# Two-layer language-model tower on one core: where the SyncE queue announces that the expert weights are loaded

## The chip, the cores and the metric

The kernel runs on one core of one Trainium2 chip. The core has five engines that each work through their own instruction list: TensorE (matrix products into PSUM), VectorE, ScalarE, GpSimd, and SyncE, which in this kernel computes nothing and issues DMAs. Engines meet only in semaphores. The metric is the device time of one execution in microseconds; of several executions the median counts.

## What is computed

The reference looks up 16 x 128 tokens in a table of 256-wide rows and adds four branches one after the other, each on a layer norm of the sum so far. They are a causal linear attention with 16 heads, a scaled 256x256 product, an attention by random features with its relu layers (256 to 1024 to 256), and a mixture of eight experts, of which each token uses one, beside a shared expert. The mixture:

```python
logits = jnp.einsum('td,ed->te', x, router_w)
top_logit = jnp.max(logits, axis=-1)
top_idx = jnp.argmax(logits, axis=-1)
score = jax.nn.sigmoid(top_logit)
xs = x * score[:, None]
g = jnp.einsum('td,edf->etf', xs, expert_gate)
u = jnp.einsum('td,edf->etf', xs, expert_up)
h = jax.nn.silu(g) * u
eo = jnp.einsum('etf,efd->etd', h, expert_down)
moe_out = jnp.einsum('te,etd->td', onehot, eo)
sh = jax.nn.silu(x @ shared_gate) * (x @ shared_up) @ shared_down
return moe_out + sh
```

All is in 32-bit floats; an expert's gate, up and down weights are 1.5 MB together.

## The kernel before

**Two parts.** In the first, sixteen tiles of 128 tokens pass through all branches in a software pipeline: `run_steps` takes a list of (lag, stage) pairs, and each engine has its own list, so the order of an engine's work is written out by hand. Each tile's scaled input and its partial result are stored to memory (`x_rows`, `home_rows`), and its tokens are entered in a list sorted by expert (`sorted_ids`). VectorE then works out a table: which expert each tile of the sorted list belongs to.

The second part is ten rounds of two expert tiles each (`expert_tiles`, once per engine). A whole tile ("W") holds 128 tokens of one expert, a half tile ("H") 64 each of two. The shapes are `["WW", "WW", "WW", "WH", "WW", "WH", "WW", "WH", "WW", "WH"]`. In a round, GpSimd has gathered the tokens by their ids, TensorE transposes them, multiplies by gate and up, ScalarE and VectorE make the gated product, TensorE transposes that and multiplies by down, VectorE adds the home rows, and GpSimd scatters the result to the output. TensorE transposes round i+1's tokens inside round i.

**Weights.** `we` holds eight experts. The first four, the residents (`RESIDENT = 4`), are loaded in the prologue. The other four, the late ones, lie over the weights of the first part and can be loaded only when those were read for the last time. Half tiles take their weights from `half_w`, two places of 1.5 MB laid over the tokens' array `H_S`; a pair is loaded (`load_halves`) for each of the four half tiles.

**SyncE's list around the change.** In the last steps of the pipeline SyncE issues the loads of the first four groups of ids (`ids0` to `ids3`, each by `load_ids`, which reads a row number from the table before each DMA). Before the very first of these it waits for the residents and raises the semaphore `experts_ready` to one (L324, L325). After the pipeline it waits until the first part's weights are read (L353 to L355), then come (L368 to L384): late experts 4 and 5 (`load_late`), ids group 4, late experts 6 and 7, a wait for the landing of 4 and 5 with a count for each in `experts_ready` (`late_is_ready`, L364 to L366), the first pair of half weights, the same for 6 and 7, ids group 5, and then the three other pairs of half weights, each after the half tile before it has been multiplied (`ey_psum`).

**Who reads the count.** TensorE does, in front of each whole tile:

```python
1438                    pe.wait_ge(S["xT_ready"], j + 1)
1439                    if KIND[j] == "W":
1440                        pe.wait_ge(S["experts_ready"], need[s] if i < ALL_BY else E - RESIDENT + 1)
1441                        by_whole(banks_of[s][1], xT[s], expert[s], GATE, F, KD).then_inc(S["eg_psum"], 1)
```

`need` is read from the table: 1 for a resident expert, 2 to 5 for the late ones; from round 6 on it is 5. `experts_ready` starts at zero.

Of the kernel before, what the change touches and what calls it, by code (L numbers as in the profile page):

```python
# [31 lines left out]
def bass_lm_tower(nc, idx, table, w_qk0, w_v0, w_out0, cb, w_qk1, w_v1, w_out1, proj, w_ff1, w_ff2,  # L32
# [12 lines left out]
    E = w_router.shape[2]  # L45
# [12 lines left out]
    RESIDENT = 4  # L58
# [5 lines left out]
    with ExitStack() as ctx:  # L64
# [3 lines left out]
        def sem(name):  # L68
            return ctx.enter_context(nc.semaphore(name))
# [146 lines left out]
        S = {n: sem(n) for n in names}  # L216
        gathered = [sem(f"gathered{t}") for t in range(GATHERS)]
        late_loaded = {e: sem(f"late_loaded{e}") for e in range(RESIDENT, E)}
# [56 lines left out]
        def _(sp):  # L275
# [33 lines left out]
            def load_ids(n):  # L309

                for j in range(IDS_FROM[n], IDS_FROM[n + 1]):
                    m = NUMBER[j]
                    parts = [(0, P, tile_row, m)] if KIND[j] == "W" else [
                        (h * HALF, HALF, half_row, 2 * m + h) for h in range(2)]
                    for at, rows_of, table_of, k in parts:
                        sp.sem_inc(S["unused"], 1)
                        first = sp.value_load(table_of[0:1, k:k + 1], min_val=0, max_val=E * SPAN * P)
                        sp.dma_start(ids[at:at + rows_of, j:j + 1], sorted_ids[bass.ds(first, rows_of), :]
                                     ).then_inc(S[f"ids_loaded{n}"], 16)

            def ids0(t):

                if t == T - 1:
                    sp.wait_ge(S["residents_loaded"], 16 * RESIDENT)  # L324
                    sp.sem_inc(S["experts_ready"], 1)  # L325
                    sp.wait_ge(S["table_ready"], 1)
                    sp.wait_ge(S["ids_scattered"], 16 * T)
                    load_ids(0)
# [11 lines left out]
            def ids3(t):  # L340
# [4 lines left out]

            run_steps([
                (1, ids0), (10, ids3), (4, ids1), (0, x_out), (8, ids2), (2, home_out),
            ])

            def load_late(e):  # L350
                sp.dma_start(we[:, e * EXPERT:(e + 1) * EXPERT], w_experts[e]).then_inc(late_loaded[e], 16)

            for name, count in (("ffn0_psum", T), ("out1_psum", T), ("ff2_psum", 2 * T), ("gate_psum", T), ("up_psum", T),  # L353
                                ("down_psum", T), ("xT_psum", MOE_SLOTS)):
                sp.wait_ge(S[name], count)  # L355
            expert_rows = w_experts.rearrange("e p n -> (e p) n")

            def load_halves(m):
                for h in range(2):
                    sp.sem_inc(S["unused"], 1)  # L360
                    first = sp.value_load(half_expert[0:1, 2 * m + h:2 * m + h + 1], min_val=0, max_val=(E - 1) * P)
                    sp.dma_start(half_w[h], expert_rows[bass.ds(first, P), :]).then_inc(half_loaded[h], 16)

            def late_is_ready(e):  # L364
                sp.wait_ge(late_loaded[e], 16)
                sp.sem_inc(S["experts_ready"], 1)  # L366

            load_late(RESIDENT)  # L368
            load_late(RESIDENT + 1)
            load_ids(4)  # L370
            load_late(RESIDENT + 2)
            load_late(RESIDENT + 3)
            late_is_ready(RESIDENT)
            late_is_ready(RESIDENT + 1)
            sp.wait_ge(S["tile_done"], T)
            sp.wait_ge(S["table_ready"], 2)
            load_halves(0)
            late_is_ready(RESIDENT + 2)
            late_is_ready(RESIDENT + 3)
            load_ids(5)  # L380
            for m in range(1, HALVES // 2):
                before_it = [j for j in range(TILES) if KIND[j] == "H"][m - 1]
                sp.wait_ge(S["ey_psum"], before_it + 1)
                load_halves(m)  # L384
# [1144 lines left out]
```

## Time and profile before

| | us |
|---|---|
| median of three runs | 665.96 (664.78 to 666.53) |
| the execution that was profiled, its own time | 664.78 |
| its span in the profile | 663.0 |
| TensorE busy | 623.6 (94%) |
| VectorE busy | 492.2 (74%) |
| ScalarE busy | 285.8 (43%) |
| GpSimd busy | 254.3 (38%) |

The span runs from the first to the last recorded instruction; the time has 1.8 us more around it. Times in the rows are microseconds from the start of the span. PE is TensorE, PEld its weight loads, DVE VectorE, ACT ScalarE, POOL GpSimd, SP SyncE; a q behind a name is the engine's sequencer. An idle time is put down to what ended it, and "issue" stands where nothing that the profile shows did.

### The profile page before, as it was taken

Reading aid. Unit: us, or ns where it says so; the run is one execution under the profiler, and the core shown is the slowest. Engines: PE = TensorE matmul, PEld = TensorE weight load, DVE = VectorE, ACT = ScalarE, POOL = GpSimd, SP = SyncE. Lnnn points to the kernel's source line nnn. Section 1 sums busy time; section 2 is a strip of 40 time slices with the busy share of each in tenths; the row PEclk is TensorE's granted clock in tenths of the full one; section 3 lists DMA queues with packets and bytes.
Section 4 is the critical chain, followed back from the end, with each engine's and each line's share of the span. In section 5 each row is a group of like instructions: output and inputs, shape, how many; then the busy total and the mean of one; then the engine's idle time right before and its main releaser. Section 6 shows DMA issues by size and latency. Waiting matters only on the chain.

```text
span 663.0 us, 15421 instructions
## 1 busy us (share of the span) xinstructions
PE 623.6 (94%) x5960; PEld 503.1 (76%) x5960; DVE 492.2 (74%) x1171; ACT 285.8 (43%) x687; POOL 254.3 (38%) x405
## 2 busy tenths in 40 slices
PE   5887799999999999999999999999999599999997
PEld 5666688887879897898889898898999455554563
DVE  3898999999999998989898998897657522322222
ACT  2335565564655545464554546455422012212221
POOL 4352235435353442415251442531222233535433
PEclk9997999999999999999999999999999989999999
DMA  7960000000000000000000000000001179263550
GB/s 251 410 283 1 9 10 2 9 11 9 17 3 18 18 10 9 10 9 10 17 3 17 10 9 18 10 10 17 17 17 33 49 253 407 65 226 102 203 216 30
DMA packets 17367, 46.85 MB, mean 71 GB/s; under 512 B 6913, under 2 KB 11536, under 8 KB 14864
## 3 DMA queue, kind: packets, MB, share of 16 engines
q1 hardware_dynamic: 13136, 37.47, 15.0%
q0 software_dynamic: 4160, 8.41, 4.0%
q8 instruction: 48, 0.79, 0.7%
q14 instruction: 23, 0.19, 0.2%
HBM read 40.54 MB, written 6.89 MB: 72 GB/s over the span
## 4 chain that ended last, share of the span: by engine, by line
PE 67%; DVE 19%; issue 6%; ACT 3%; DMA 3%; POOL 1%; another core or an unknown queue 0%; SPq 0%; POOLq 0%; DVEq 0%; ACTq 0%
PE ps L1137 62%; DVE stats L720 3%; PE ps L1142 2%; DVE H_S L779 2%; DVE rdenTA L802 2%; PE ps L1294 1%; DMA sorted_ids<-tokens,slot_u 1%; DVE qf L892 1%; DVE rdenTB L913 1%; DVE qkA L765 1%; DVE mv L721 1%; ACT qkA L698 1%; DVE x L736 1%; DVE H_S L736 1%; DMA H_S<-table,idx_sb 1%
## 5 line engine op out<-in xcount | busy, mean ns | idle before, releaser
L419 POOL TENSOR_TENSOR var_eps<-mv,ln_eps 128x1 f32<-128x1 f32 x112 | 24.6, 220 | 281.4 <-DVE mv L721 278.8
L1137 PE MATMUL ps<-yTC,we 128*128 128x128 f32 x1024 | 123.1, 276 | 0.0
L1137 PEld LDWEIGHTS ps<-yTC,we 128*128 128x128 f32 x1024 | 120.0, 193 | 1.3 <-issue 0.2
L1137 PE MATMUL ps<-we,yTA 128*128 128x256 f32 (+1 forms) x272 | 90.2, 468 | 5.5 <-issue 4.3
L1137 PEld LDWEIGHTS ps<-we,yTA 128*128 128x128 f32 x272 | 50.6, 199 | 27.8 <-issue 23.9
L420 POOL TENSOR_TENSOR rstd<-var_eps,pow_half 128x1 f32<-128x1 f32 x112 | 63.8, 570 | 8.8
L1137 PE MATMUL ps<-we,ffT 128*128 128x256 f32 x256 | 60.8, 380 | 0.0
L1137 PE MATMUL ps<-we,yTB 128*128 128x256 f32 (+1 forms) x176 | 54.9, 441 | 0.0
L1137 PEld LDWEIGHTS ps<-we,ffT 128*128 128x128 f32 x256 | 47.2, 190 | 6.9
L1137 PEld LDWEIGHTS ps<-we,yTB 128*128 128x128 f32 x176 | 32.2, 191 | 13.9 <-issue 11.5
L779 DVE TENSOR_TENSOR H_S<-ps,causal_sb 128x512 f32<-128x512 f32 x64 | 39.9, 677 | 3.0 <-PE ps L1137 3.0
L913 DVE RECIPROCAL rdenTB<-ps 128x256 f32<-128x256 f32 x16 | 28.1, 1753 | 9.6 <-PE ps L1137 9.6
L1137 PEld LDWEIGHTS ps<-yTA,we 128*128 128x128 f32 x256 | 31.0, 196 | 4.7 <-issue 4.5
L1137 PE MATMUL ps<-yTB,we 128*128 128x128 f32 x256 | 32.0, 278 | 2.4 <-ACT yTB L589 2.3
L517 POOL DMA_INDIRECT ffT<-home_rows,ids x20 | 20.5, 1023 | 34.7 <-DMA out<-tmpA,ids 21.7
L1137 PE MATMUL ps<-yTA,we 128*128 128x128 f32 x256 | 33.0, 283 | 0.6 <-ACT yTA L558 0.6
L1137 PEld LDWEIGHTS ps<-yTB,we 128*128 128x128 f32 x256 | 29.8, 192 | 4.0 <-ACT yTB L589 3.3
L1137 PE MATMUL ps<-we,hT 128*128 128x256 f32 x128 | 31.3, 387 | 1.6 <-DVE hT L1086 1.5
L564 ACT ACTIVATE xA<-ps,cols_sb 128x128 f32<-128x128 f32 x64 | 18.2, 368 | 32.0 <-PE ps L1137 32.0
L629 ACT ACTIVATE kf<-kf 128x1024 f32<-128x1024 f32 x16 | 16.9, 1057 | 34.6 <-DVE kf L901 34.6
L720 DVE BATCH_NORM_STATS2 stats<-H_S 128x6 f32<-128x256 f32 x64 | 27.2, 425 | 5.5 <-DMA H_S<-table,idx_sb 3.9
L1127 DVE TENSOR_TENSOR tmpA<-ps,ffT 128x256 f32<-128x256 f32 x10 | 4.2, 425 | 36.0 <-DMA ffT<-home_rows,ids 21.5
(216 smaller groups left out, 1326.3 us busy)
## 6 DMA issues: line engine op xcount, KB each, us to landing
we<-w_experts SPq DMA_DIRECT2D x8, 1536.0 KB, 18.6
H_S<-w_experts SPq DMA_DIRECT2D x8, 1536.0 KB, 8.1
we<-w_ff SPq DMA_DIRECT2D x2, 1024.0 KB
x_rows<-send_x SPq DMA_DIRECT2D x16, 128.0 KB
home_rows<-send_home SPq DMA_DIRECT2D x16, 128.0 KB
rows_sb<-rows SPq DMA_DIRECT2D x1, 1664.0 KB, 6.4
we<-w_qk SPq DMA_DIRECT2D x2, 512.0 KB
we<-w_v SPq DMA_DIRECT2D x2, 256.0 KB
```

Source lines behind the costliest of these rows:

```text
L419: link(pool.tensor_tensor(var_eps[:, k:k + 1], mv[:, k, 1:2], ln_eps[:], ALU.add))
L420: pool.tensor_tensor(rstd[:, k:k + 1], var_eps[:, k:k + 1], pow_half[:], ALU.pow).then_inc(S[f"rstd{k}_ready"], 1)
L517: pool.indirect_dma_start(out=home[s], out_offset=None, in_=home_rows, in_offset=by_id(j), bounds_check=T * P - 1, oob_is_err=False).then_ ...
L564: act.activation(xA[:, c, :], qk0[:, c * P:c * P + P], ACT.Identity, bias=qk0_bias[:, c:c + 1]).then_inc(S["x_ready"], 1)
L629: act.activation(flat(kf[:]), flat(kf[:]), ACT.Exp).then_inc(S["kexp_out"], 1)
L720: link(dve.bn_stats(stats[:, k], src))
L736: return dve.scalar_tensor_tensor(out=dst, in0=buf, scalar=rstd[:, k:k + 1], in1=rest, op0=ALU.mult, op1=ALU.add)
L779: dve.tensor_tensor(S_sb[:, b], by4(sc[b]), causal_sb[:].unsqueeze(1).broadcast_to([P, 4, P]), ALU.mult).then_inc(S["scores_masked"], 1)
L802: dve.reciprocal(rdenTA[:], denA[:]).then_inc(S["rden0_ready"], 1)
L913: dve.reciprocal(rdenTB[:], nd1[:, D:2 * D]).then_inc(S["rden1_ready"], 1)
L1137: return pe.matmul(o, a, b, start=start, stop=stop)
L1142: ins = pe.transpose(dst[:, c * P:(c + 1) * P], src[:, c * P:(c + 1) * P], id_sb[:])
```

## The change

Both edits are in SyncE's list. The wait for the residents and its count leave `ids0`. The waits for the late experts with their counts leave their places around the first pair of half weights, and all five counts now stand in one block behind ids group 5. No DMA is added, taken away or put in another order; only waits and counts move. `load_late` is called in the same place, and the lines of the file behind it shift by up to four.

```diff
             def ids0(t):
 
                 if t == T - 1:
-                    sp.wait_ge(S["residents_loaded"], 16 * RESIDENT)
-                    sp.sem_inc(S["experts_ready"], 1)
                     sp.wait_ge(S["table_ready"], 1)
                     sp.wait_ge(S["ids_scattered"], 16 * T)
                     load_ids(0)
...
+            load_late(RESIDENT)
+            load_late(RESIDENT + 1)
+            load_ids(4)
+            load_late(RESIDENT + 2)
+            load_late(RESIDENT + 3)
+
             expert_rows = w_experts.rearrange("e p n -> (e p) n")
...
-            def late_is_ready(e):
-                sp.wait_ge(late_loaded[e], 16)
-                sp.sem_inc(S["experts_ready"], 1)
-
-            load_late(RESIDENT)
-            load_late(RESIDENT + 1)
-            load_ids(4)
-            load_late(RESIDENT + 2)
-            load_late(RESIDENT + 3)
-            late_is_ready(RESIDENT)
-            late_is_ready(RESIDENT + 1)
             sp.wait_ge(S["tile_done"], T)
             sp.wait_ge(S["table_ready"], 2)
             load_halves(0)
-            late_is_ready(RESIDENT + 2)
-            late_is_ready(RESIDENT + 3)
             load_ids(5)
+            sp.wait_ge(S["residents_loaded"], 16 * RESIDENT)
+            sp.sem_inc(S["experts_ready"], 1)
+            for e in range(RESIDENT, E):
+                sp.wait_ge(late_loaded[e], 16)
+                sp.sem_inc(S["experts_ready"], 1)
             for m in range(1, HALVES // 2):
```

In SyncE's list, at the first pair of half weights (`H_S<-w_experts`) behind the last two late experts (`we<-w_experts`), up to the first load of ids group 5:

```order
 L318 DMA ids<-sorted_ids 128x1
-L351 DMA we<-w_experts 128x3072 x2
-L361 TENSOR_LOAD half_expert [waits late_loaded4,late_loaded5,tile_done,table_ready]
-L361 ISA x2
...
-L317 TENSOR_LOAD tile_row [waits late_loaded6,late_loaded7]
+L349 DMA we<-w_experts 128x3072 x2
+L365 TENSOR_LOAD half_expert [waits tile_done,table_ready]
+L365 ISA x2
...
+L317 TENSOR_LOAD tile_row
 L317 ISA x2
```

The DMAs stand as they stood; the waits for the four late experts are gone from in front of the half weights and of the ids. They come back further down in SyncE's list, behind the last load of ids group 5 and in front of the second pair of half weights, together with the wait for the residents:

```order
 L318 DMA ids<-sorted_ids 64x1
-L361 TENSOR_LOAD half_expert [waits ey_psum]
-L361 ISA x2
...
+L365 TENSOR_LOAD half_expert [waits residents_loaded,late_loaded4,late_loaded5,late_loaded6,late_loaded7,ey_psum]
+L365 ISA x2
```

All five counts of `experts_ready` lie at this point now. TensorE's list is the same in both kernels. This is where it first reads the count, here with the line numbers of before (`yA` are the gathered tokens, `yTA` their transpose):

```order
 L1412 MATMUL ps<-id_sb,yB 128x128 [waits x_loaded1]
 L1412 MATMUL ps<-id_sb,yB 128x128
 L1434 TENSOR_LOAD tile_expert
 L1434 ISA x2
 L1436 TENSOR_LOAD tile_need
 L1436 ISA x2
 L1434 TENSOR_LOAD tile_expert
 L1434 ISA x2
 L1436 TENSOR_LOAD tile_need
 L1436 ISA x2
 L1137 ISA [waits experts_ready,xT_ready]
 L1137 MATMUL ps<-we,yTA 128x512
```

Nothing moved on this engine.

## Rows read from the trace of the kernel before

**Rows 1.** The page: busy time with share, and the chain that ended last.

```profile
PE 623.6 (94%) x5960; PEld 503.1 (76%) x5960; DVE 492.2 (74%) x1171; ACT 285.8 (43%) x687; POOL 254.3 (38%) x405
PE 67%; DVE 19%; issue 6%; ACT 3%; DMA 3%; POOL 1%; another core or an unknown queue 0%; SPq 0%; POOLq 0%; DVEq 0%; ACTq 0%
```

**Rows 2.** Timeline, 526 to 541 us: start, length, engine, line, operation [idle before].

```profile
526.06 0.44 PE L1412 MATMUL ps<-id_sb,yB 128*128 128x128 f32 x2 [0.90 <-DMA yB<-x_rows,ids]
...
529.25 0.50 PEld L1137 LDWEIGHTS ps<-we,yTA 128*128 128x128 f32 x2 [3.00 <-issue]
529.26 6.49 PE L1137 MATMUL ps<-we,yTA 128*128 x8 [2.76 <-issue]
```

**Rows 3.** Windows of the rounds: busy time by engine, granted clock, DMA share.

```profile
core 0: us, PE busy (x) PEld busy (x) DVE busy (x) ACT busy (x) POOL busy (x), PEclk, DMA share, GB/s
544.70:646.20 101.50, 98.58 (x400) 55.54 (x401) 28.09 (x47) 24.03 (x48) 46.09 (x46) 1.00 0.55 205
544.70:557.50 12.80, 12.35 (x44) 7.27 (x44) 3.06 (x5) 3.04 (x6) 5.50 (x6) 1.00 1.00 402
569.80:583.70 13.90, 12.64 (x62) 6.21 (x60) 4.14 (x8) 2.94 (x6) 7.52 (x8) 1.00 0.21 66
583.70:596.00 12.30, 12.11 (x44) 7.41 (x45) 3.18 (x5) 3.04 (x6) 5.12 (x6) 1.00 0.77 290
```

**Rows 4.** By line, start of semaphore instructions: residents' count, weights read, TensorE's wait.

```profile
L325 SPq EVENT_SEMAPHORE  x1: 17/17/17, 513.6 to 513.6; - x1
...
L355 SPq EVENT_SEMAPHORE  x3: 28/28/28, 535.1 to 535.2; - x3
...
L1440 PEldq EVENT_SEMAPHORE  x1: 51/51/51, 529.0 to 529.0; - x1
```

**Rows 5.** Timeline of SyncE's queue, 524 to 567 us.

```profile
524.29 10.73 SPq L318 DMA_DIRECT2D ids<-sorted_ids  x9
535.28 0.81 SPq L351 DMA_DIRECT2D we<-w_experts  x2
536.90 5.36 SPq L318 DMA_DIRECT2D ids<-sorted_ids  x5
542.26 0.72 SPq L351 DMA_DIRECT2D we<-w_experts  x2
547.10 1.14 SPq L362 DMA_DIRECT2D H_S<-w_experts  x2
557.12 8.96 SPq L318 DMA_DIRECT2D ids<-sorted_ids  x8
```

**Rows 6.** By line: the counts for late experts 4, 5 and then 6, 7.

```profile
L366 SPq EVENT_SEMAPHORE  x2: 17/17/17, 543.0 to 545.8; - x2
...
L366 SPq EVENT_SEMAPHORE  x2: 17/17/17, 551.6 to 555.4; - x2
```

**Rows 7.** Landing of the first half pair by its line, and first half matmuls.

```profile
DMA to landing us min/median/max: 12.6/12.6/12.6
...
573.40 3.65 PE L1137 MATMUL ps<-H_S,yTB 128*64 128x512 f32 x16
```

**Rows 8.** The resident loads in the prologue by line: length of an issue in ns.

```profile
L297 SPq DMA_DIRECT2D we<-w_experts x4: 435/449/2914, 19.4 to 23.3; - x4
```

**Rows 9.** Windows of 1 us, columns as in group 3, where the clock changed.

```profile
19.00:20.00 1.00, 1.00 (x9) 1.00 (x9) 1.00 (x3) 0.00 (x0) 0.00 (x0) 0.75 1.10 455
528.00:529.00 1.00, 0.00 (x0) 0.00 (x0) 0.31 (x2) 0.00 (x0) 0.85 (x1) 0.55 0.05 0
534.00:535.00 1.00, 1.00 (x2) 0.36 (x2) 0.39 (x1) 0.00 (x0) 0.00 (x0) 0.54 0.24 66
```

**Rows 10.** Timeline of TensorE in the prologue, where matmuls began again.

```profile
15.95 2.00 PE L1137 MATMUL ps<-qz,qkA 32*128 32x256 f32 x16 [1.99 <-ACT qz L576]
```

## The prediction

> **What bounds the kernel now.** I read the page first, then the tail by windows, then SyncE's own queue. The page gives TensorE 94% busy and the chain that ended last lies 67% on it [rows 1]. The wait that the change moves stands in front of the first expert matmul, so the place to read is where the sixteen token tiles end and the expert rounds begin. There TensorE turns over the gathered tokens of round 0 by 526.5 us, reads four registers and starts the first expert matmul (weights loaded at 529.25) [rows 2]. From there on it is the bound: the stretch from round 1 to round 8, 101.5 us, holds 98.58 us of TensorE work, so 2.9 us of idle time is all that a later start could find to eat in them [rows 3]. Nothing else is near: ScalarE and VectorE are each busy about 3 to 4 us of a round of 12 to 14 us.
>
> What released that first matmul? Three things had to be there: the transposed tokens, the registers, and a count of one in `experts_ready`. SyncE raised that count at 513.6 us [rows 4], more than 15 us before TensorE asked for it. So in the kernel before this wait costs nothing; the matmul came when the registers had been read.
>
> **What the change does, part by part.**
>
> *The signal is moved, not removed.* SyncE runs its list strictly in order. `experts_ready` goes to one only behind everything now written ahead of it: nine id loads (unchanged, 524.3 to 535.0), two late experts, five id loads, two late experts, the first half pair, eight id loads [rows 5]. TensorE's order is the same, instruction by instruction; it just stands at its first expert matmul until that count comes. What is queued behind the waiting matmul is the whole of round 0: the other matmuls, the transposes of round 1's tokens, and with them ScalarE's copies, VectorE's gating, and GpSimd's next fetches. All wait.
>
> *When does SyncE get there?* I replay its queue with the rows of before.
> (a) Up to 543.0 nothing changes: the last two late experts are issued at 542.26 to 542.98 [rows 5], and the waits in front of the late experts were over by 535.2 [rows 4]. None of this waits for an expert matmul, so there is no deadlock and no loop.
> (b) The first half pair. Before, it stood behind the landing of the second late expert, whose count went up at 545.8; from there the two loads took until 547.10 + 1.14 = 548.24, that is 2.4 us [rows 5, 6]. Now only conditions long met stand before it: 543.0 + 2.4 = 545.4.
> (c) The eight id loads of the last group. Before, from the fourth late expert's count at 555.4 to 557.12 + 8.96 = 566.08: 10.7 us [rows 5, 6]. The pace elsewhere is a little quicker: nine such loads in 10.73, five from the end of the second expert issue (536.09) to 542.26, or 1.23 each, so eight for 9.9 us [rows 5]. I take 10.7, as it is the same eight, with the same step from a half load to an id load in front; 9.9 is the lower end. 545.4 + 10.7 = 556.1.
> (d) The waits of the five counts. Residents are in since the prologue, late experts land at 545.8 (second), and 551.6 and 555.4 (third and fourth) [rows 6], all before 556.1. The first tile needs the first count only.
> (e) From count to matmul I take the step seen before, from the end of the wait at 529.0 to the weights at 529.25: 0.25 us [rows 2, 4]. The first expert matmul stands at 556.35.
>
> The stall is 556.35 − 529.25 = **27.1 us**, all of it on the path that sets the end.
>
> *The two lines that may look like gains.* The first half pair is issued 2.8 us earlier and the last ids about 11 us earlier. Both are worth nothing: the first half matmuls start at 573.4, while the pair, issued at 547.10, lands 12.6 us later at 559.7 [rows 3, 7]. The DMA engines are already full from 544.7 to 557.5 (share 1.00 in that window [rows 3]), so earlier issue moves bytes by little anyway. What hides them is TensorE's three rounds; that cover is still there and is even 27 us thicker.
>
> *Cost of more in the queue.* With the half pair issued 2.8 us earlier and the ids behind it, up to four 1.5 MB loads are pending while ids are issued. The trace of before has no such moment, but the prologue has a fuller one: of the four resident loads, issued behind the layer weights, one took 2.9 us to issue instead of 0.44 [rows 8]. In (b) of before, with three loads pending, an issue took no longer than elsewhere. The bounds are 0 and +2.5 us; I take 0, since the nearest row in size is that of the tail.
>
> *The clock.* TensorE stops at 526.5, and the granted clock fell to its lower level (1.2 GHz, shown as 0.50) in the slice 528 to 529, before the first expert matmul; it rose again in the slice 534 to 535, at about 534.9 by the share 0.54 [rows 9]. Eight matmuls of the first tile took 6.49 us there. So before, too, round 0 starts at the lower level, and its price is already in the 663.0 us. Idle for 30 us instead of 3 it will start at the same lower level; I add 0. Another place of the trace bounds it: in the prologue the clock rose at about 19.5 (share 0.75 in the slice 19 to 20), 3.5 us after the matmuls began again at 15.95, against 534.9 − 529.25 = 5.7 us here [rows 9, 10]. Half of such a stretch is lost, so the spread of 2.2 us is worth 1.1 us, mostly downwards. The Trainium skill ("TensorE: Matmul & The Clock Gate", Part 1) says that the number of slow matmuls at such a start varies from run to run of one and the same kernel. By that sentence the term would not be a fixed 0 but differ between executions, while by these rows it could be anywhere in the 1.1 us; the sum is the same by both.
>
> *What gives back.* At most the 2.9 us of TensorE's idle time in rounds 1 to 8 [rows 3]. Most of it is register reads and the turn from one tile to the next, which a later start doesn't remove. GpSimd's early fetches (rounds 0 and 1, home rows of round 0) will be long in, but it was VectorE that waited for those, not TensorE. I take 0.
>
> **The sum.** The profiled execution took 664.78 us, its span is 663.0. 663.0 + 27.1 = 690.1 of span, 664.78 + 27.1 = 691.9 of time. This execution was the lowest of three; the median of the runs is 665.96, 1.2 us above it. I put half of that on top: **692.5 us**.
>
> **Rivals.**
> 1. *SyncE is held up by its own DMA queue* while it issues the last eight ids behind four pending loads. For it: the 2.9 us issue in the prologue. Against: none of the loads in the tail shows it. +2.5 us: 695. Chance 0.10.
> 2. *Part of the stall is eaten later.* TensorE's idle time of rounds 1 to 8 goes, and the ids pace is the quick one (−0.8), the clock rises sooner (−1.1). 692.5 − 2.9 − 0.8 to 1.1: about 688.5. Chance 0.09.
> 3. *Not slower at all.* One mechanism: the count is not what TensorE waits for, since SyncE gets through its list before TensorE has its registers. It decides at 529.25: SyncE's last id load would have to be issued by then, but it issues the first late expert only at 535.28 [rows 5]. Or the late start is hidden because the rounds are paced by the expert loads and not by TensorE; then the DMA share would be near 1.00 in every window, and it is 0.21 to 0.77 from round 3 on [rows 3]. The price would be 0: 666. Chance 0.04, of which 0.01 for a gain out of the earlier loads (2.8 us at the most: 663).
> 4. *The clock stays low for the whole of round 0.* The 9.8 us of the round that ran at the full level (534.9 to 544.7) would take twice as long: +9.8, 702. For it: a longer pause than any in this trace. Against: it rose within 6 us of steady matmuls in both places. Chance 0.03.
>
> The forecast itself has 0.74.
>
> **How the numbers follow.** The forecast's own range is 690 to 694.5: 9.9 instead of 10.7 for the ids, 1.1 for the clock, and the 1.75 us between the lowest and highest run. To leave out no more than 2 in 10 it takes in rivals 1 and 2: 688.0 to 697.0. A measurement of this kernel can tell about 0.3% (2 us) from no change. Slower by more than that is everything but rival 3: 0.96; within it 0.03; faster 0.01.
>
> **What would show it.** Right, step by step: no `experts_ready` count from SyncE until the last id load is issued; the half pair issued near 543.7, the last id load ending near 556; TensorE idle from 526.5 to about 556.3, with the idle time put down to a wait, and the granted clock 0.50 through it and for some 3 to 6 us after; from there each round as long as before (12.3 to 13.9 us), so the last matmul at about 686. VectorE's waits for home rows in rounds 0 and 1 should shrink. Wrong: a first expert matmul clearly before 555 (SyncE quicker than replayed) or after 558 (its queue held up), a round of another length, or a span above 663 that sits in another place than between 526 and 556. The whole fails if TensorE starts at 529 as before.

## The result and the profile after

The changed kernel took 689.2 us (median of 4, 688.22 to 691.95) against 665.4 for the kernel before on the same chip: 1.037 times (95% interval 1.033 to 1.041), so 24 us slower. A second set on another chip gave 1.039 (1.036 to 1.042), 26 us. The forecast was 692.5 in a range of 688.0 to 697.0. The execution that was profiled took 687.8 us and has a span of 686.0, 23.0 us longer than before.

The page of the changed kernel, its chain that ended last by engine, now has SyncE's queue in it, which was at 0% in [rows 1]:

```profile
span 686.0 us, 15421 instructions
PE 619.5 (90%) x5960; PEld 500.2 (73%) x5960; DVE 492.1 (72%) x1171; ACT 285.8 (42%) x687; POOL 254.0 (37%) x405
PE 65%; DVE 20%; issue 5%; ACT 3%; SPq 3%; DMA 2%; POOL 0%; another core or an unknown queue 0%; POOLq 0%; DVEq 0%; ACTq 0%
```

No engine does more work than before: VectorE, ScalarE and GpSimd are busy as long as they were, to 0.3 us, and TensorE 4.1 us less (3.1 of it in the first part, 1.0 in round 0). The span has a hole. The timeline of TensorE shows it, where [rows 2] had 2.76 us of idle time:

```profile
524.41 0.44 PE L1408 MATMUL ps<-id_sb,yB 128*128 128x128 f32 x2 [0.84 <-DMA yB<-x_rows,ids]
553.66 5.52 PE L1133 MATMUL ps<-we,yTA 128*128 x8 [28.81 <-SPq L376]
...
596.58 3.65 PE L1133 MATMUL ps<-H_S,yTB 128*64 128x512 f32 x16
```

L376 of the changed file is a late expert's count, right behind the residents' own count (L373). The profile puts the wait of 28.81 us on that block. SyncE's queue up to there, the counterpart of [rows 5]:

```profile
522.86 10.12 SPq L318 DMA_DIRECT2D ids<-sorted_ids  x9
533.24 0.81 SPq L349 DMA_DIRECT2D we<-w_experts  x2
534.86 5.13 SPq L318 DMA_DIRECT2D ids<-sorted_ids  x5
540.03 0.91 SPq L349 DMA_DIRECT2D we<-w_experts  x2
541.78 1.51 SPq L366 DMA_DIRECT2D H_S<-w_experts  x2
544.51 8.83 SPq L318 DMA_DIRECT2D ids<-sorted_ids  x8
```

The last id load ends at 544.51 + 8.83 = 553.34, and TensorE's first expert matmul follows 0.32 us later. Windows of the changed kernel, columns as in [rows 3]: two stretches of the wait, the part of round 0 at the lower clock, the rest of round 0, and rounds 1 to 8:

```profile
526.00:550.00 24.00, 0.00 (x0) 0.00 (x0) 0.82 (x4) 0.00 (x0) 3.99 (x4) 0.51 0.72 269
550.00:553.60 3.60, 0.00 (x0) 0.00 (x0) 0.00 (x0) 0.00 (x0) 0.00 (x0) 0.50 1.01 430
553.70:557.30 3.60, 3.60 (x5) 1.53 (x6) 0.00 (x0) 0.00 (x0) 0.00 (x0) 0.50 0.99 423
557.40:568.10 10.70, 10.44 (x42) 6.31 (x40) 3.26 (x6) 3.04 (x6) 2.55 (x3) 1.00 0.20 54
568.10:669.60 101.50, 98.95 (x401) 55.77 (x402) 28.65 (x48) 24.04 (x48) 46.10 (x46) 1.00 0.39 141
```

Behind the one wait VectorE and GpSimd finish 0.82 and 3.99 us of work; from 550 us on all five engines stand still and only the DMA engines go on. The 101.5 us from the start of round 1 hold 98.95 us of TensorE's work, 98.58 before: the rounds themselves are as long as they were.

The 23.0 us of span come together like this, each stretch taken from the two timelines (*change* is after less before):

```
stretch                                        before    after   change
start to end of the first part's last matmuls  522.67   521.22    -1.45
to the end of the first token transposes         3.83     3.63    -0.20
to the first expert matmul                       2.76    28.81   +26.05
round 0                                         15.50    14.44    -1.06
start of round 1 to the end of the span        118.24   117.90    -0.34
```

### The profile page after: what moved, and what is told of

Same layout as the page of the kernel before. It is cut to its first block, busy times and chain, and to the rows that moved or that the text cites. A ratio compares the mean times of both kernels' runs of the same rounds, so it can differ in the third digit from the quotient of the medians.

```text
span 686.0 us, 15421 instructions
## 1 busy us (share of the span) xinstructions
PE 619.5 (90%) x5960; PEld 500.2 (73%) x5960; DVE 492.1 (72%) x1171; ACT 285.8 (42%) x687; POOL 254.0 (37%) x405
## 3 DMA queue, kind: packets, MB, share of 16 engines
q1 hardware_dynamic: 13136, 37.47, 14.4%
## 4 chain that ended last, share of the span: by engine, by line
PE 65%; DVE 20%; issue 5%; ACT 3%; SPq 3%; DMA 2%; POOL 0%; another core or an unknown queue 0%; POOLq 0%; DVEq 0%; ACTq 0%
PE ps L1133 61%; DVE stats L716 3%; PE ps L1138 2%; DVE H_S L775 2%; DVE rdenTA L798 1%; SPq L318 1%; PE ps L1290 1%; SPq L317 1%; DVE qf L888 1%; DVE rdenTB L909 1%; ACT qkA L694 1%; DMA home_rows<-send_home 1%; DVE mv L717 1%; DVE x L732 1%; DVE H_S L732 1%
## 5 line engine op out<-in xcount | busy, mean ns | idle before, releaser
L1133 PE MATMUL ps<-we,yTA 128*128 128x256 f32 (+1 forms) x272 | 89.3, 464 | 31.1 <-SPq L376 28.8
L1114 DVE SCALAR_TENSOR_TENSOR kf<-kf,ps 128x512 f32<-128x512 f32 x10 | 6.9, 688 | 47.7 <-ACT kf L689 47.7
L689 ACT ACTIVATE kf<-ps 128x512 f32<-128x512 f32 x10 | 6.0, 597 | 80.2 <-PE ps L1133 80.2
L513 POOL DMA_INDIRECT ffT<-home_rows,ids x20 | 20.5, 1024 | 28.7 <-DMA out<-tmpA,ids 15.7
```

The costliest lines, as they stand in the source:

```text
L513: pool.indirect_dma_start(out=home[s], out_offset=None, in_=home_rows, in_offset=by_id(j), bounds_check=T * P - 1, oob_is_err=False).then_ ...
L1114: dve.scalar_tensor_tensor(out=eg2[s], in0=eg1[s], scalar=1.0, in1=banks_of[s][1], op0=ALU.add, op1=ALU.mult).then_inc(S["eg_ready"], 1)
L1133: return pe.matmul(o, a, b, start=start, stop=stop)
```

## The experiments

Below, *tail* is the time from the end of the first part's last matmuls (the last product with `hT`) to the end of the span, in the one profiled execution of each kernel: 140.3 us before, 164.8 in the changed kernel. It leaves out the first part, whose end lay anywhere from 520.7 to 526.2 us in these profiles, though no experiment touches it. Two profiles of the same kernel gave tails 0.5 us apart (experiment 1) and 1.3 us apart (experiment 7). The intervals of the timed comparisons reach 1.3 to 2.8 us to either side.

**1. The changed kernel again.**

> The changed kernel as it is, for a closer ratio and a second look. Theory (the count's place in SyncE's list is the whole price): the first expert matmul starts 26 to 27 us later after the first transposes than before, the clock gives back about 1 us, so 23.5 to 26.5 us slower than before. If the 1.6 us by which the first part ended earlier in the one profile belonged to the change, this look shows the first part shorter again by 1.5 us; if it is the spread of executions, it doesn't.

Measured: 1.0386 (1.0358 to 1.0415), 690.2 against 664.2 us. The wait was 28.25 us this time, the tail 165.3. The first part ended at 522.84, as late as in the kernel before (522.67). Its being earlier in the first profile was the spread of executions, and the price is 24 to 26 us.

**2. Only the residents' count goes back.**

```diff
                 if t == T - 1:
+                    sp.wait_ge(S["residents_loaded"], 16 * RESIDENT)
+                    sp.sem_inc(S["experts_ready"], 1)
                     sp.wait_ge(S["table_ready"], 1)
...
             load_ids(5)
-            sp.wait_ge(S["residents_loaded"], 16 * RESIDENT)
-            sp.sem_inc(S["experts_ready"], 1)
```

> Only the residents' count goes back to its old place; the four late counts stay behind the last ids. Theory: the late counts cost nothing, since late experts are first read some 50 us later, so this is the time of before within 1 us. Rival (the late counts, or the earlier issue of the half pair and the last ids, carry part of the price through the DMA queue): 2 us or more above before; if the earlier issue were a gain, 1 us or more below it.

Measured: 0.9994 (0.9975 to 1.0013). Two lines of the change carry its whole price; the four late counts cost nothing that can be told, and the earlier half pair and ids bring nothing. The reason given for the late counts was wrong, though. They are first needed not 50 us later but in round 2, by its second tile, as experiment 9 shows. Here they went up at 555.3 us, and that tile began 3.5 us behind them:

```profile
555.33 3.69 PE L1133 MATMUL ps<-we,yTA 128*128 x8 [0.15 <-SPq L376]
558.86 3.60 PE L1133 MATMUL ps<-we,yTB 128*128 x8
```

The first tile's 0.15 us are put down to that block as well. Other rounds begin with as short a gap and no releaser (0.21 us at round 1 of the kernel before), so that it waited for a count is not shown. The late counts are free by 3.5 us here, not by 50.

**3 and 4. The count at two places between.** In experiment 3 it stands behind the first half pair, in experiment 4 behind the issue of late expert 5:

```diff
             load_halves(0)
+            sp.wait_ge(S["residents_loaded"], 16 * RESIDENT)
+            sp.sem_inc(S["experts_ready"], 1)
             load_ids(5)
```

```diff
             load_late(RESIDENT + 1)
+            sp.wait_ge(S["residents_loaded"], 16 * RESIDENT)
+            sp.sem_inc(S["experts_ready"], 1)
             load_ids(4)
```

> The residents' count stands between the first half pair and the last eight ids; the rest as in the changed kernel. Theory: TensorE starts when SyncE is through the half pair, 10 us earlier than in the changed kernel, so 14 to 17 us slower than before. Rival (something else releases TensorE, such as the landing of the late experts): the same 24 us as the changed kernel.

> The residents' count stands behind the issue of late experts 4 and 5, ahead of ids group 4. Theory: SyncE is there at about 536.1 us, so TensorE starts at about 536.4 instead of 529.25: 6 to 7.5 us slower than before. Rival (the price is not proportional to the place, since TensorE's idle time later eats the first few us): under 4 us slower.

Measured: 1.0236 (1.0199 to 1.0273), which is 15.7 us, and 1.0087 (1.0055 to 1.0118), 5.8 us. TensorE's timeline of experiment 3, then of 4:

```profile
543.14 5.57 PE L1133 MATMUL ps<-we,yTA 128*128 x8 [18.45 <-SPq L372]
```

```profile
537.91 5.46 PE L1133 MATMUL ps<-we,yTA 128*128 x8 [9.12 <-SPq L357]
```

Waits of 9.1, 18.5 and 28.3 to 28.8 us, less the 2.76 that the registers took before, are 6.4, 15.7 and 25.5 to 26.1 us, and the kernels are 5.8, 15.7 and 24 to 26 us slower. From the moment at which TensorE asks for it, the price is the place of the count in SyncE's queue, us for us, and nothing of it is eaten later. By the same account the way from 513.6 us up to that moment (529.0 in the kernel before, [rows 4]) is free, though no run puts the count in between. Landing of the late experts as the cause is excluded: in experiment 4 TensorE started at 537.91, 0.3 us after late experts 4 and 5 had only been issued.

**5. TensorE kept busy through the wait.** The changed kernel with

```diff
+                if i == 0:
+                    for _ in range(430):
+                        matmul(banks_of[0][1][:, 0:P], ones_sb[:], ones_sb[:], True, True)
                 for s, j in tiles_of(i):
                     pe.wait_ge(S["xT_ready"], j + 1)
```

and 30 more of these on either side of the first transposes.

> The changed kernel with 490 extra small matmuls (128x128, half floats, results overwritten) on TensorE: 30 ahead of the first token transposes, 30 behind them and 430 behind the register reads, so that TensorE works through nearly all of its wait. Theory (round 0's slow start is the clock that fell in the pause): the granted clock stays at 1.00, the eight matmuls of the first tile take 3.7 us instead of 5.5 to 5.8, and the time is 1.5 to 2.5 us under the changed kernel's, so about 24 us above before. Rival (they are slow for another reason, such as the DMA burst into the same memory): they stay above 5 us.

Measured: 1.0372 (1.033 to 1.0415). Its timeline and windows:

```profile
535.95 21.32 PE L1133 MATMUL ps<-ones_sb 128*128 128x128 f16 x379 [0.49 <-issue]
558.06 3.69 PE L1133 MATMUL ps<-we,yTA 128*128 x8 [0.79 <-SPq L376]
```

```profile
530.00:558.00 28.00, 24.67 (x430) 24.04 (x430) 0.23 (x1) 0.00 (x0) 4.00 (x4) 1.00 0.78 296
558.06:561.75 3.69, 3.69 (x9) 1.78 (x10) 0.69 (x1) 0.60 (x1) 0.00 (x0) 1.00 1.00 426
```

The clock stayed at 1.00 and the eight matmuls took 3.69 us, while the DMA engines were full (share 1.00 in the second window, against 0.99 in the slow stretch of the changed kernel, 553.7 to 557.3). So the slow start is the clock and not the DMA burst. Round 0 was 12.67 us long instead of 14.4 to 14.7, yet the tail is 164.2 against 164.8 and 165.3: the count came 1.0 to 1.6 us later behind the transposes, 0.7 to 0.8 of it because SyncE's nine id loads took 10.80 us in this profile instead of 10.0 to 10.1. The expected gain of 1.5 to 2.5 us is not seen in the times: the ratio is 0.9 us under that of experiment 1 and no lower than that of the first measurement, all inside the intervals.

**6. The kernel before, kept busy.** 30 such matmuls ahead of the first transposes, 40 behind them.

> The kernel before with 30 such extra matmuls ahead of the first token transposes and 40 behind them, in gaps where TensorE is idle. Theory (round 0 of before starts at the lower clock as well): the clock stays up, the first eight matmuls take 3.7 us instead of 5.2 to 6.5, 1.5 to 3 us faster than before. Rival: no difference, as the lower clock is not what makes them slow.

Measured: 0.9996 (0.9971 to 1.0022), so no gain that can be told, where 1.5 to 3 us were expected. The clock part held, the rest did not:

```profile
529.75 2.40 PE L1137 MATMUL ps<-ones_sb 128*128 128x128 f16 x40
534.08 3.69 PE L1137 MATMUL ps<-we,yTA 128*128 x8 [1.93 <-issue]
```

The 40 matmuls stand ahead of the register reads in TensorE's list. The first expert matmul came 4.16 us behind the transposes instead of 2.76, and half of what the clock gave was paid back in front of it; the tail was 138.6 instead of 140.3. The clock part also held in the timed executions: the mean granted clock over an execution was 0.990 with these matmuls and 0.985 without.

**7. The registers first.** TensorE reads round 0's four registers ahead of its first transposes:

```diff
-            def expert_tiles(i):
+            def registers_of(i):
                 expert, need = {}, {}
...
+                return expert, need
+
+            first_registers = registers_of(0)
+
+            def expert_tiles(i):
+                expert, need = first_registers if i == 0 else registers_of(i)
```

> The kernel before with TensorE's four register reads of round 0 moved ahead of its first token transposes, where it waits for the gathered tokens anyway. Theory (in the kernel before the first expert matmul waits for the registers alone): it starts right behind the transposes, 2.2 to 2.7 us sooner, and since the clock fell only after that point, round 0 also starts at the full clock and wins 1.5 to 2.8 us more: 3.5 to 5.5 us faster than before. Rival (something else is late next, such as the transposed tokens' copy or the count): under 1 us.

> The kernel with the four register reads first, once more beside a variant. Theory: again about 2.2 us faster than before, 1.0 to 3.5. In its look the eight first matmuls take 5.2 to 6.5 us, since the clock fell in the pause before them. If the one earlier look was a slow draw, 3.7 us stand there instead.

Measured: 0.9967 (0.9947 to 0.9988) and, repeated on another chip, 0.9963 (0.9943 to 0.9983): 2.2 to 2.5 us faster than the kernel before, in the range of the repeat's expectation and under the first one's 3.5 to 5.5. The first profile, timeline and windows:

```profile
524.49 0.69 PE L1412 MATMUL ps<-id_sb,yB 128*128 128x128 f32 x2 [1.11 <-DMA yB<-x_rows,ids]
524.97 6.39 PE L1137 MATMUL ps<-we,yTA 128*128 x8
```

```profile
522.00:524.00 2.00, 0.44 (x2) 0.20 (x2) 1.71 (x9) 0.38 (x1) 0.33 (x1) 0.94 0.54 164
524.00:526.00 2.00, 1.51 (x4) 0.99 (x5) 1.71 (x9) 0.38 (x1) 0.00 (x0) 0.50 0.09 9
```

The first expert matmul follows the transposes at once, so the registers were all that it waited for in the kernel before. But the clock had already fallen, some 2.5 us behind the first part's last matmuls at 521.27, so the second half of the expected gain is missing: 6.39 us for the eight matmuls here, and 4.88 in the repeat, below the 5.2 to 6.5 expected there. The tails were 137.6 and 136.4 us.

**8. The same, 30 matmuls between registers and transposes.**

> The same with 30 extra matmuls ahead of the register reads. Theory: the clock is already up there without them, so nothing more is won: within 1 us of the kernel with the registers first. Rival (the clock falls in the short pause before the transposes in some executions): 1 to 2 us faster than that kernel.

The expectation places the 30 matmuls ahead of the register reads; in the kernel that ran they stand behind them, directly in front of the first transposes.

Measured: 0.9967 (0.9947 to 0.9987). The profile has the eight matmuls at 3.64 us and the clock at 1.00, but the 30 matmuls pushed the transposes back: 2.70 us behind the first part instead of 1.67. The tail was 136.3. The expectation had the clock up without these matmuls as well, and experiment 7 shows that it was not. The outcome, no further gain, agrees with the expectation for another reason. Over the twelve timed executions the mean granted clock was 0.990 against 0.987 in experiment 7, which is 2 us of TensorE's time won; in the profile, 1.0 us of it went into the later transposes, and 0.73 into a new wait in round 2, which the next experiment has too.

**9. 24 matmuls ahead of the register reads.**

> The same with 24 extra matmuls ahead of the register reads in TensorE's list, not behind them, so that the array works while its sequencer reads. Theory: the transposes are not pushed back (1.7 us from the end of the last first-part matmuls to them, not 2.7), the clock stays at 1.00, the first eight matmuls take 3.7 us; from that end to the end of the span about 135.5 us against 140.3 before and 137.6 with the registers first alone; so 3.5 to 5 us faster than before. Rival (the tail's gain is given back elsewhere): no faster than the kernel with the registers first.

Measured: 0.9952 (0.9932 to 0.9972), 3.2 us faster than the kernel before, a little under the expected range and no different from experiment 7 within the intervals. The transposes were pushed back more (3.12 us behind the first part), which fits registers that are read only after the extra matmuls have been handed out: the 1.77 us of idle time between them and the transposes have no releaser. And there is the new wait in round 2. TensorE's timeline, and the last count of SyncE by its line:

```profile
550.44 3.70 PE L1137 MATMUL ps<-we,yTA 128*128 x8 [0.21 <-issue]
555.13 3.70 PE L1137 MATMUL ps<-we,yTB 128*128 x8 [1.00 <-SPq L366]
```

```profile
L366 SPq EVENT_SEMAPHORE  x1: 17/17/17, 554.9 to 554.9; - x1
```

The second tile of round 2 waits for the fourth late count, that of expert 7. In the kernel before, the count came at 555.4 [rows 6], and that tile's matmuls began at 561.08, so 5.7 us of slack lie between them. Whatever makes the first rounds earlier by more than that, or the counts later, meets the loads of the late experts. The tail of this profile, 138.9 us, is 3.4 us above the 135.5 that were expected; 1.0 us is this wait and 1.5 the transposes, and TensorE also stood for 2.2 us in round 3, with no releaser shown, which I leave open.

**10. Late experts together.**

```diff
             load_late(RESIDENT + 1)
-            load_ids(4)
             load_late(RESIDENT + 2)
             load_late(RESIDENT + 3)
+            load_ids(4)
```

> The kernel before with all four late experts issued together, ids group 4 behind them instead of between them. Theory: the count for the last late expert comes 1 to 3 us earlier than 555.4 (the DMA engines no longer run short at 544 to 545), but the tile that reads it starts its matmuls at 561.1 anyway, so no difference in time: within 1 us of before. Rival (the last count is what round 2 waits for): faster by those 1 to 3 us.

Measured: 1.0025 (1.0005 to 1.0044), 1.7 us slower by the timing, where none was expected. The last count came at 554.2, 1.2 us earlier than in the kernel before, with the late loads issued at the same time. In its one profile the tail is 140.4 us against 140.3, and no stretch of it differs by more than 0.4. The mean granted clock over the twelve timed executions was 0.9841 against 0.9866 for the kernel before, and that difference is 1.7 us of TensorE's time (0.0025 of 664 us). So the lower clock can account for the difference in time; whether the edit lowers it or it is chance stays open.

**11. Both, with ten extra matmuls between registers and transposes.**

> Both: late experts together, the registers read first, and 10 extra matmuls between registers and transposes. Theory: TensorE's second tile of round 2 comes at about 555 to 557 and no longer waits for the last count (1.0 and 0.7 us in the two kernels where it did); with ten extra matmuls only, the transposes are not pushed back (1.7 us behind the first part instead of 2.7). From the end of the first part to the end of the span 134 to 136 us against 140.3 before; 3.5 to 5.5 us faster than before. Rival (ten matmuls don't hold the clock up): eight first matmuls above 5 us, and 2 to 3.5 us faster.

Measured: 0.9964 (0.994 to 0.9988), medians 660.3 against 663.6 us. The tail in its profile is 135.3 us, in the 134 to 136 that were expected, the eight matmuls take 3.64 us, and no wait for the last count is left. The transposes began 2.35 us behind the first part, not 1.7, with 0.61 us of that a wait for the gathered tokens. The clock stayed up:

```profile
523.98 0.73 PE L1137 MATMUL ps<-ones_sb 128*128 128x128 f16 x10 [1.01 <-issue]
525.32 0.44 PE L1412 MATMUL ps<-id_sb,yA 128*128 128x128 f32 x2 [0.61 <-DMA yA<-x_rows,ids]
527.34 0.44 PE L1412 MATMUL ps<-id_sb,yB 128*128 128x128 f32 x2 [1.58 <-DMA yB<-x_rows,ids]
527.62 3.64 PE L1137 MATMUL ps<-we,yTA 128*128 x8
```

This profile alone would not show that ten matmuls do it, since its first expert matmul came 4.65 us behind the first part and the clock fell only after 5.4 us in the kernel before. The timed executions speak for it: their mean granted clock was 0.990, as with 24 and 30 matmuls (0.991 and 0.990), against 0.987 in experiment 7 and in the kernel before beside it.

The timed gain of 2.4 us by the ratio (0.8 to 4.0) is below the expected 3.5 to 5.5 and less than the 5.0 us of the two tails. Part is that the profiled execution of the kernel before had a long start of round 0 (6.49 us for eight matmuls that took 4.9 to 6.8 us wherever the clock had fallen); the rest is not settled. The versions with the registers first all beat both kernels, and the intervals don't tell them apart. The simplest, experiment 7, is the one to take.

## Why the prediction was right, point by point

The mechanism was the one forecast. The terms (a), (c), the clock and what gives back came out 0.3 to 1.1 us shorter than taken, all to the same side, and one of the prediction's own signs of being wrong did occur.

- **What bounds it.** Held. TensorE bounds the tail, and the count was on time before: with it back in place (experiment 2) the time is that of before.
- **(a) SyncE up to the last late expert.** From the end of the first transposes, replayed 542.98 − 526.50 = 16.5 us, measured 540.94 − 524.85 = 16.1. The nine id loads took 10.12 us instead of 10.73.
- **(b) The half pair.** 2.4 us; measured 543.29 − 540.94 = 2.35.
- **(c) The eight ids.** 10.7 us taken, with 9.9 as the lower end; measured 553.34 − 543.29 = 10.05. It was 0.65 us too long. The prediction took the step in front to be the same in both kernels, from a half load to an id load; in its rows it ran from the fourth late expert's count, and from there to the first id load passed 557.12 − 555.4 = 1.7 us, against 544.51 − 543.29 = 1.2 here. The eight loads themselves took 8.83 us against 8.96.
- **(d), (e) Counts and restart.** Measured 0.32 against 0.25 us. The stall was 28.81 − 2.76 = 26.05 us, in the repeat 25.5, against 27.1. That the first tile needs the first count only held; the late counts are needed sooner than I came to think afterwards (experiment 9).
- **The clock.** I added 0, with 1.1 us downwards as the bound. In the profile it gave 1.06, the largest miss among the terms: the clock rose 3.7 us after the restart (0.82 in the slice 557 to 558) against 5.7. That does not need the longer pause: with TensorE's pause back at 2.3 us (experiment 2) the eight matmuls took 5.19 us, less than the 5.52 here. The same eight matmuls took 4.88 to 6.75 us in the nine profiles in which the clock had fallen. The Trainium skill ("TensorE: Matmul & The Clock Gate", Part 1) says that the number of slow matmuls at such a start differs between runs of one kernel. The traces agree: 5.52 and 5.79 us in the two profiles of the changed kernel, 6.39 and 4.88 in the two of experiment 7.
- **What gives back.** 0 taken, 2.9 us as the bound; measured 0.3 from round 1 to the end, and no more than that in experiments 1 to 4.
- **Half a microsecond of median.** I put 0.6 us on top for the runs around the profiled one. Against the medians of the same chip the price was 23.8 us, in the repeat 26.1. The forecast's 26.5 was 0.4 to 2.7 too much, from (a), (c) and the clock. Putting on half of the 1.2 us was a compromise and not a mechanism: with all of it, the price against the median would have been the 27.1 of the stall.
- **A sign that misled.** A first expert matmul clearly before 555 us was to mean that SyncE is quicker than replayed. It came at 553.66, 2.7 us ahead of the replayed 556.35. Of that, 1.65 us are the transposes' earlier end (524.85 against 526.50), the spread of executions, and only 1.05 the quicker queue; in the repeat it came at 555.15. A sign in absolute times can't tell the two apart, a distance from the transposes can.
- **The rivals.** SyncE held up by its own queue: with the late experts and the half pair issued ahead of them, the eight id loads took 8.8 to 9.4 us (8.83 in the changed kernel) against 8.96 before, so by 0.4 us at most and not by 2.5. Partly eaten: not beyond 0.3 us. Not slower: excluded by the times. Clock low for a whole round: excluded by the window 557.4 to 568.1 at 1.00.

## What to carry to other kernels

A semaphore count that another engine waits for belongs at the first point of the queue at which it is true. Moving it back should be free up to the moment at which the other engine asks for it (an estimate of 15 us here, from 513.6 and 529.0); beyond that, everything written ahead of it is added to the wait, even where it costs nothing for its own sake. In this kernel these were id loads of about 1.1 us each with their register reads. To price such a move, replay the issuing engine's queue with its own durations up to the new place, and compare the end with the first use on the waiting engine; the answer here was good to 1.6 us in 26. And look for the next reader of each count that moves along, as its slack (5.7 us in the kernel before, 3.5 in experiment 2) is what a later speed-up will run into.

## What had not been expected

The granted clock fell about 2.5 us after the first part's last full matmuls in one execution (experiment 7), though the first transposes ran in between and no idle time of TensorE was longer than 1.67 us. In the kernel before ([rows 9]) and in the changed kernel it fell 5.4 us after them, in the repeat of the changed kernel 2.4 us. Matmuls of 128x128 in the gap kept it up in every profile that has them. They are not free where the sequencer has something to read behind them: 24 of them ahead of four register reads moved the transposes back by 1.5 us.

And the first part, untouched by every experiment, ended within a band of 5.5 us from one execution to the next, which is what limits all these comparisons. Most of the band goes with the clock at the very start. The granted clock over the first 30 us was 1.00 in the profiles whose first part ended at 520.7 to 522.5 us, 0.94 in those at 522.2 to 523.0, 0.89 at 523.3 to 524.7, and 0.83 at 526.2. Among the timed executions of one kernel, too, those with the higher mean clock were the faster ones.
